# An fp8 attention stage: VectorE's preparation of the next batch spread over other steps

**Profile.** One profiled execution on the slowest core, in us unless ns is written; L12 is line 12 of the kernel. 1 busy time (PEld: TensorE's weight loads), 2 busy tenths in 40 slices (PEclk: granted clock), 3 DMA queues, 4 the chain that ended last, 5 costly groups with the idle time before them and its releaser, 6 DMA issues. The chain is left out here.

```text
span 2264.7 us, 41312 instructions
## 1 busy us (share of the span) xinstructions
PE 1916.5 (85%) x12949; PEld 1186.2 (52%) x12949; DVE 1714.2 (76%) x4078; ACT 1370.8 (61%) x3527; POOL 1004.7 (44%) x1285
## 2 busy tenths in 40 slices
PE   6999889999679999999999998599378666888888
PEld 3444355666356666666666666466144234333334
DVE  4899758465578989989989888566687676888855
ACT  0777621343168888888888787233166665577743
POOL 4444200443375666655566543432774343343210
PEclk7999869999899999999999999699599878799979
DMA  5677420688230000000010000542798311677610
GB/s 148 149 182 180 126 91 1 204 245 260 71 62 19 17 20 22 20 20 22 17 20 20 12 4 4 207 146 71 198 249 226 109 38 26 147 190 187 148 35 38
DMA packets 258373, 223.66 MB, mean 99 GB/s; under 512 B 36607, under 2 KB 237970, under 8 KB 257906
## 3 DMA queue, kind: packets, MB, share of 16 engines
q1 hardware_dynamic: 234866, 179.26, 29.2%
q0 software_dynamic: 12240, 32.39, 5.6%
q10 hardware_dynamic: 11056, 9.38, 1.3%
HBM read 142.50 MB, written 79.32 MB: 98 GB/s over the span
## 5 line engine op out<-in xcount | busy, mean ns | idle before, releaser
L3603 POOL TENSOR_TENSOR f_hr<-f_hr,half_pow 128x4 f32<-128x4 f32 x192 | 214.0, 1115 | 159.3 <-DVE f_hr L3423 157.7
L966 ACT ACTIVATE a_PT<-bank 128x512 f32<-128x512 f32 x384 | 214.0, 603 | 87.3 <-PE bank L720 80.6
L852 DVE TENSOR_REDUCE a_nm<-bank 128x2 f32<-128x512 f32 x384 | 242.8, 684 | 26.2 <-PE bank L713 22.2
L3516 ACT ACTIVATE f_Pm<-bank,f_nmax 128x128 f32<-128x128 f32 x512 | 182.1, 378 | 95.7 <-DVE f_nmax L3438 95.4
L713 PE MATMUL bank<-a_stack_k,a_stack_q 57*128 57x256 bf16 (+1 forms) x768 | 164.0, 298 | 84.9 <-DVE a_nm L852 46.6
L3304 PE MATMUL bank<-f_cut_w,f_zc 128*128 128x512 f16 x768 | 201.2, 386 | 13.9 <-DVE f_raw L3433 7.6
L3597 POOL TENSOR_TENSOR f_Pm<-f_Pm,f_rs 128x512 f32<-128x512 f32 x128 | 137.5, 1074 | 150.3 <-DVE f_rs L3443 150.3
L3423 DVE TENSOR_REDUCE f_hr<-f_sq 128x4 f32<-128x516 f32 x192 | 132.2, 689 | 84.7 <-ACT f_sq L3551 83.7
L966 ACT ACTIVATE f_cut_w<-bank 128x512 f32<-128x512 f32 x256 | 141.6, 600 | 51.1 <-PE bank L720 41.4
L852 DVE TENSOR_REDUCE spare<-bank 128x2 f32<-128x512 f32 x256 | 162.2, 681 | 7.7 <-PE bank L713 6.3
L720 PE MATMUL bank<-a_stack_q,a_stack_k 60*128 60x256 bf16 (+1 forms) x768 | 157.5, 290 | 4.3 <-ACT a_PT L966 4.1
(11 more groups left out here) (419 smaller groups left out, 4948.9 us busy)
## 6 DMA issues: line engine op xcount, KB each, us to landing
o<-a_sums SPq DMA_DIRECT2D x32, 512.0 KB
cut<-a_parts SPq DMA_DIRECT2D x64, 192.0 KB
cut<-a_parts SPq DMA_DIRECT2D x96, 128.0 KB
m_w<-in_w SPq DMA_DIRECT2D x32, 368.0 KB
moe_out<-m_oe ACTq DMA_DIRECT2D x32, 256.0 KB
cut<-spare SPq DMA_DIRECT2D x32, 192.0 KB, 3.5
cut<-spare SPq DMA_DIRECT2D x48, 128.0 KB, 2.7
spare<-cut SPq DMA_DIRECT2D x32, 192.0 KB, 3.6
```

Of the source, the lines that this page charges most:

```text
L852: v.tensor_reduce(self.nm[:, g % 2, :, at % self.J, at // self.J], self.k.bank[h % 3][:, :].rearrange("p (n m) -> p n m", n=2), AX.X, ALU. ...
L966: a.activation(self.PT[:, h % 8, :, :].rearrange("p m n -> p (m n)"), self.k.bank[3 + h % 3][:, :], ACT.Exp).then_inc(self.a_exp.sem, 1)
L3516: x = a.activation(self.Pm[:, i, j * P:(j + 1) * P], ps[:, j * P:(j + 1) * P], ACT.Exp, bias=self.nmax[:, i, j:j + 1], accum_out=self.rs[: ...
L3603: g.tensor_tensor(f, f, self.k.half_pow[:, 0:self.HPB], ALU.pow).then_inc(self.g_hr.sem, 1)
```

**Starting point.**

| | us |
|---|---|
| median of 3 runs | 2248.9 (2239.39 to 2255.82) |
| the profiled execution | 2266.52 |
| its span in the profile | 2264.7 |
| busy: TensorE / VectorE / ScalarE / GpSimd | 1916.5 / 1714.2 / 1370.8 / 1004.7 |
| 880 to 960 us (inside the stage), busy of 80 us: TensorE / VectorE / ScalarE / GpSimd | 73.19 / 72.76 / 66.72 / 49.96 |
| first projection of batch 0's input on TensorE | at 614.88 |

**Task.**

```python
# end of the layer before: every token adds its 6 expert rows, weighted
y_pairs = ob[buf_idx] * w_s[:, None]
y = jnp.zeros((T, D), xf.dtype).at[t_s].add(y_pairs)
...
# the fp8 attention, on x after a layernorm
ln_out = _ln(hidden_states, ln_w, ln_b)
q = _fp8_linear_pertensor(ln_out, wq, wq_scale, q_in_scale).reshape(b, s, g, hpg, d)
q = _ln(q, qln_w, qln_b)          # the same for k; v without _ln
core = _gqa(q, k, v).reshape(b, s, nh * d)
... # qx against kx, vx of the context in the same way: xout
cat = jnp.concatenate([core, xout], axis=-1)
catq = _div_clamp_fp8(cat, proj_smooth)
return jnp.einsum('bsi,oi->bso', catq, wproj) * (proj_in_scale * proj_w_scale)

def _div_clamp_fp8(x, scale):
    y = jnp.clip(x.astype(jnp.float32) / scale, -FP8_MAX, FP8_MAX)
    y = y.astype(jnp.bfloat16).astype(jnp.float32)
    return _fp8_roundtrip(y)
```

**Modification.** The five constants that place the pieces are changed: the stage begins at step -20 instead of -15, the gathers begin at -28 instead of -23, and the additions, which were one a step from -20 to -15, come two at a time in two of four steps from -23 to -20. The moments come two steps sooner, the second moments two, the shift, the transposition and the scaling one. The rounding of the input is cut in two: the clamp and the mask of the exponent are done in step -10, the last three operations in step -9.

```diff
-    HPB, NSQ, NRAW, NHR, NCB, PRE, FIRST = BANK // HD1, 2, 3, 4, 5, 8, -15
+    HPB, NSQ, NRAW, NHR, NCB, PRE, FIRST = BANK // HD1, 2, 3, 4, 5, 8, -20
...
-    GATHERED, ADDED, MOMENTS, SECOND, SHIFTED, TURNED, SCALED, CLIPPED = -23, -20, -14, -13, -12, -11, -10, -9
+    GATHERED, ADDED = [-28, -27, -26, -25, -24, -23], [-23, -22, -22, -21, -21, -20]
+    MOMENTS, SECOND, SHIFTED, TURNED, SCALED, CLIPPED, ROUNDED = -16, -15, -13, -12, -11, -10, -9
...
         for j in range(TOP_K):
-            b = self.batch(w, self.ADDED + j)
+            b = self.batch(w, self.ADDED[j])
             if b is not None:
                 self.combine.add(v, self.rows, b, j)
         b = self.batch(w, self.CLIPPED)
+        if b is not None:
+            self.clip_z(v, b)
+        b = self.batch(w, self.ROUNDED)
         if b is not None:
             self.round_z(v, b)
...
-    def round_z(self, v, b):
-        c = self.k.dve
-        zb, zm, zs = (x.rearrange("p j c t -> p (j c t)") for x in (self.zc[:, b % 2], self.zm[:, :, :, :], self.zs[:, :, :, :]))
+    def of_z(self, b):
+        return [x.rearrange("p j c t -> p (j c t)") for x in (self.zc[:, b % 2], self.zm[:, :, :, :], self.zs[:, :, :, :])]
+
+    def clip_z(self, v, b):
+        c, (zb, zm, _) = self.k.dve, self.of_z(b)
         c.after(self.z_scaled)
         c.mark(v.tensor_scalar(zb, zb, -FP8_MAX, None, ALU.max))
         c.after()
-        c.mark(v.tensor_scalar(zm.bitcast(U16), zb.bitcast(U16), 0x7F80, None, ALU.bitwise_and))
-        c.after()
+        self.z_clipped = c.mark(v.tensor_scalar(zm.bitcast(U16), zb.bitcast(U16), 0x7F80, None, ALU.bitwise_and))
+
+    def round_z(self, v, b):
+        c, (zb, zm, zs) = self.k.dve, self.of_z(b)
+        c.after(self.z_clipped)
         c.mark(v.tensor_scalar(zm, zm, 2.0 ** -6, self.GRID, ALU.max, ALU.mult))
         c.after()
         c.mark(v.tensor_tensor(zs, zb, zm, ALU.add))
...
             for j in range(TOP_K):
-                b = self.batch(w, self.GATHERED + j)
+                b = self.batch(w, self.GATHERED[j])
                 if b is not None:
                     self.combine.gather(g, self.rows, b, j)
```

**After the run.** Faster: a run takes 0.85% less time than it did.

Over 8 runs each the changed kernel took 2232.4 us (2226.6 to 2240.8) and the kernel before 2254.4 us (2239.4 to 2262.0): a ratio of 0.9915, 95% interval 0.9886 to 0.9944. That is 22 us less by the medians and 19 us by the ratio. The forecast was 2232 us.

The account below looks back on a forecast made before the run. VectorE was taken to set the stage's pace. About 1.05 us a batch times 15 full batches gave 16 us, plus 0 to 3 us for the pipeline's fill, for a forecast of 2232 us, range 2214 to 2254.

Parts of the forecast that it names:

- The gathers end no wait, so starting them sooner is worth nothing.: In the stage's steady state, starting the gathers five steps sooner was claimed to gain nothing.
- Moved work is a zero sum except where it fills idle time.: Where VectorE is the limit, work that only changes its step gains nothing, except in idle time of even steps.
- Both light even steps shrink to the heavy one, 0.70 + 0.35 = 1.05 us a batch.: Both even steps with less work ahead shrink to the one behind the second moments, gaining about 1.05 us a batch.
- The light step that I priced at 0.35 us: The second light even step, 5.01 us to the end of the rounding's addition, against 4.66 us for the heavy step.
- The odd steps' own wait stays.: In the odd steps the wait hangs on VectorE's own multiplication and was claimed to stay; no size given.
- the prediction's way to the other side: TensorE's output product and scores finish too late; odd steps wait about 0.5 us more each, costing 30 us: 2263 us.
- 0 to 3 us for the fill of the pipeline.: At the pipeline's fill, additions leave the path before the first projection: a gain of 0 to 3 us.
- about 51 us: The time a batch was said to take in the stage where the change acts, with VectorE setting the pace.

**Why the prediction was right.**

The eight steps of a batch are told apart by their phase, the step's number modulo 8. A step's unit part runs from VectorE's maxima to the end of the unit's rounding, and the pieces of the next batch stand behind it; means are over the 14 inner batches of the 16. The light even steps are phases 2 and 6, which stood behind a lone addition in the kernel before, the heavy ones phases 4 and 0. The stage is the time from the first to the last of the 128 maxima.

**The main cause.** VectorE sets the pace of the fp8 attention, about 48 us a batch: over 480 us of it the other engines waited for it, and it waited for nothing but ScalarE's squares, 42.4 us. In its even steps it needs two squares from ScalarE. Where VectorE arrives early, because only one addition stands behind the odd step before, ScalarE still has transposed heads to copy and one square and the exponentials to do before the second square, and VectorE waits; in the two light even steps the exponentials began 1.64 and 2.13 us behind the maxima before, 0.81 and 0.90 us after. The change puts 1.4 to 1.6 us of work behind each of the four odd steps, and the waits of the two light even steps are mostly filled: their unit part fell from 5.88 to 5.09 us and from 6.32 to 5.70 us. The stage's 127 steps went from 751.0 to 731.5 us, and the kernel from 2254.4 to 2232.4 us. That this is the cause is shown by two runs in which only the places of the six additions differ from the kernel before: with three of them ahead of each light even step these took 5.09 and 5.78 us, the stage 739.1 us and the kernel 0.9912 of its time (0.9825 to 0.9999); with none ahead of them they took 6.16 and 6.68 us and the stage 771.5 us. The exponentials moved with them, 0.82 and 1.14 us behind the maxima in the first and 1.89 and 2.49 us in the second. The stage's times also hold the other terms named below; the two light steps explain 9 of the 20.5 us that the second lost.

**Step by step.**

- "The gathers end no wait, so starting them sooner is worth nothing." Right as far as the runs show: with gathers and additions moved as in the change and all else as before, the stage took 755.3 us, 4.3 more than before, the kernel 1.0011 of its time (0.9934 to 1.0089), and the additions moved without the gathers brought a gain. Their early start only makes the early additions possible.
- "Moved work is a zero sum except where it fills idle time." Right: the moved pieces took 8.13 us a batch before and 8.17 us after. It doesn't hold for longer chains of pieces that wait for each other: three additions in a row take 1.65 us, and the version with two such triples had pieces of 8.93 us a batch.
- "Both light even steps shrink to the heavy one, 0.70 + 0.35 = 1.05 us a batch." The mechanism was right, the size was not: they gave 0.62 + 0.79 = 1.41 us. The light step that I priced at 0.35 us was compared with a heavy step of phase 4, in which the rounding's addition took 1.30 us; after the change the addition in that light phase mostly took 0.41 us. I had put the 1.30 us down to GpSimd being at its division then, from rows that show only VectorE. GpSimd's rows show it at the division in the light step too: there the addition began 0.68 us behind the division (967.00 against 966.32) and took 0.63 us, in the heavy step 0.02 us behind it (954.26 against 954.24) and took 1.30 us. The other heavy step, phase 0, took 4.02 us to the end of the addition, in the mean, where the one that I measured took 4.66.
- "The odd steps' own wait stays." Wrong for one of four. The odd step of phase 5 has one addition ahead of it where it had the shift and one, and its unit part grew by 0.61 us, because the output product, the scores and the projection on TensorE come too late. With phase 4 ahead of it, whose part fell by 0.24 us, the two lost 0.37 us. This was the prediction's way to the other side, which gave it to all four odd steps at 0.5 us; it came true in one. With three additions ahead of it, two of them taken from behind phases 2 and 3 and nothing else moved, it took 4.35 us instead of 4.90.
- The net, 1.13 us a batch, met the forecast 1.05 partly by luck, because a gain that was priced too low, two that were left out and a loss that was left out nearly cancel: 1.41 from the two light steps, 0.47 from phases 1 and 4, less 0.61 and small ones. Neither of the two gains left out comes from the light steps. Phase 1 gave 0.23 because two of its steps before ran partly at half of TensorE's clock and none after, and phase 4 gave 0.24 because its rounding's addition was held up by GpSimd's division in 6 steps instead of 12.
- The 2232 us were also luck in their last digits. They are 2248.9 us, the median of three runs, less 17; the kernel before took 2254.4 us over eight runs, and the change gained 22 us by the medians and 19 by the ratio. Measured a second time, the changed kernel gained 10 us by the medians (2251.3 to 2241.1) and 15 by the ratio, 0.9932 (0.9897 to 0.9967).
- "0 to 3 us for the fill of the pipeline." From the first gather to the first maximum it took 54.2 us before (590.5 to 644.7) and 53.5 after (580.6 to 634.1): 0.7 us. The first eight steps after that gave 3.6 us; in them the granted clock was 0.93 before and 1.00 after, and no run shows what part of the gain is the clock's.
- The batch of "about 51 us" was read from one batch of 50.4 us, in which the step with the halved clock, just named, ran 6.3 us where most of its phase ran 4.5. The mean is 48.4 us. It entered no term of the sum.
- The cut rounding was counted only as part of evening out. In one piece again it leaves the next even step as it was (5.05 us), and lengthens the next odd one from 4.31 to 4.80 us, the stage from 728.9 to 738.6 us on the same chip; the totals, 2236.2 and 2241.1 us, do not show it.

**Where more of the gain went.** In phase 6 of the changed kernel the rounding's addition is held up by GpSimd's division in 13 of 14 inner batches and takes 1.29 us instead of 0.42. The changed kernel with three additions behind phase 4 instead of one has that in 1 of 14, a phase 6 of 5.10 us instead of 5.70, and a stage of 711.6 us; it took 0.9812 (0.9739 to 0.9885) of the time before. Part of what the change could bring was thus lost to two new costs, the wait of phase 5 and this meeting in phase 6. Why the first cures the second I argue from one step of each: there the second square waits 0.17 instead of 0.25 us, so the addition comes 0.07 us earlier after the maxima, and is recorded 0.05 us ahead of the division instead of 0.02 us behind it. No run isolates it.

**What to carry to other kernels.**

In a software pipeline in which engines walk one list of steps, work that can be moved isn't placed by evening out the load of the pacing engine alone; look, for each kind of step, at how long it takes behind much and behind little work, and put the movable work ahead of the steps that wait. Taking work from ahead of a step that didn't wait can open a new wait there, and how much has to stay is the step's own: ahead of phase 5 one addition was not enough (4.90 us, with three 4.35), ahead of phase 1 it was. And compare the repeated part by its own first and last row, since the whole span can differ by 10 us for other reasons.

**What was not expected of the hardware.**

**A near tie for the port goes either way, and the recorded starts don't tell which.** VectorE's rounding addition and GpSimd's division begin almost together in the even steps. GpSimd's and VectorE's rows of the changed kernel in phase 2:

```profile
877.36 1.32 POOL L3606 TENSOR_TENSOR f_Pm<-f_Pm,f_rs 128x512 f32<-128x512 f32 x1
```

against phase 6:

```profile
901.25 1.03 POOL L3606 TENSOR_TENSOR f_Pm<-f_Pm,f_rs 128x512 f32<-128x512 f32 x1
```

At 877.36 the division takes 1.32 us and the addition, begun 0.01 us later, 0.41; at 901.25 the division takes its usual 1.03 us and the addition, begun 0.02 us later, 1.29. So either the division is lengthened by 0.3 us or the addition by 0.9 us, though the division is recorded first in both. Counted over the even steps of the inner batches in all eight profiles: recorded 0.05 us or more ahead of the division, the addition took its 0.42 us in all 72 steps; 0.05 us or more behind it, it was lengthened in all 135; in between, it was lengthened in 82 of 241. Wherever it was lengthened, it ended 1.31 to 1.33 us after the division's start. The Trainium skill, "SBUF — State Buffer", section "Who interferes with whom", says that the port pair of these two engines is an exclusive lock, that an operation of VectorE with two inputs in SBUF contends for it with a GpSimd operation that reads SBUF, and that the order of issue decides who blocks. The trace agrees where the starts lie 0.05 us or more apart; closer ones it does not put in order.

**A lost port may be free.** In phase 4 of the changed kernel the addition lost in 6 of 14 batches and the step took 5.9 instead of 5.3 us, but the next then took 6.0 to 6.1 instead of 6.7: 12.0 us for the two either way, since phase 5 waits for work of TensorE's in any case.

**A gather sometimes slows VectorE too.** Beside the issue of an indirect DMA on GpSimd the mask of 128x512 uint16 took 0.53 us in 5 of 15 steps of the inner batches after, and 0.28 us in the others and wherever no gather stood beside it. Which gathers do it no run shows. One of the five:

```profile
892.57 0.53 DVE L3460 TENSOR_SCALAR f_cm<-f_cb 128x512 uint16<-128x512 uint16 x1
```

**A step held up by the port can bring a halved clock behind it.** In the kernel before TensorE waits for VectorE's product f_raw ahead of phase 1: 1.65 us in ten of the inner batches, but 2.55 us in the two in which the addition of phase 0 had been held up. Behind these two the granted clock fell to 0.50, the lower of its two levels. VectorE's and TensorE's rows of one of them, and the window in which the clock (third number from the right) was down:

```profile
983.13 1.53 PE L3285 MATMUL bank<-f_wproj,f_cb 128*128 128x256 bf16 x8 [2.55 <-DVE f_raw L3433]
...
988.25 0.69 DVE L3423 TENSOR_REDUCE f_hr<-f_sq 128x4 f32<-128x516 f32 x1 [2.17 <-ACT f_sq L3551]
```

```profile
984.00:986.00 2.00, 2.00 (x12) 1.90 (x10) 2.00 (x7) 1.50 (x8) 0.00 (x0) 0.50 0.03 8
```

VectorE waits 2.17 us where 0.38 is usual, and the step takes 6.3 us instead of 4.5. With nothing behind the light odd steps TensorE waited 2.53 us there in seven inner batches, and the clock fell behind four of them, and behind one wait of 2.14 us. The changed kernel has no such wait over 1.9 us, and its clock did not fall in the inner batches. Why the clock fell behind some of these waits and not behind others, no run shows.

**Untouched code ahead of the stage takes one of two times.** The stage's first gather stood at 590.5 us in the profile before and at 580.6 us in that after, but at 590.6 us in the second profile of the very same changed kernel. Between 120 and 330 us the granted clock (the third number from the right) was 0.91 in the first of these and 0.85 in the second, as it was before. The changed kernel, first profile:

```profile
120.00:330.00 210.00, 190.14 (x1898) 99.42 (x1898) 172.84 (x391) 134.51 (x265) 61.32 (x139) 0.91 0.58 153
```

its second:

```profile
120.00:330.00 210.00, 190.88 (x1844) 98.22 (x1843) 163.84 (x363) 131.11 (x261) 60.97 (x139) 0.85 0.58 149
```

TensorE is busy for the same 190 us, with 54 matmuls fewer. The other five profiles fall in the same two groups: 579.8 to 582.0 us with a clock of 0.91 to 0.93 in the four kernels that were measured together on one chip, 593.0 us with 0.86 in the one that was measured with the second profile on another. What makes the clock fall there was not tried, and no run shows whether the chip decides it.
